# Copying a recurrent memory earlier on ScalarE, and adding overwritten matmuls at the stage boundaries of a four-stage network

### What is the reference?

```python
x = x + attention_with_memory(norm(x))   # stage a
x = x + experts_top4_plus_shared(norm(x))  # stage b
x = x + window_attention_ssm_mlp(norm(x))  # stage c
x = x + experts_top1(norm(x))            # stage d

def step(carry, inp):          # stage a, 16 segments of 32 tokens, 16 heads of 64
    mem, z = carry
    q_s, k_s, v_s, qn_s, kn_s = inp
    scores = jnp.einsum('bhnd,bhmd->bhnm', q_s, k_s) * SCALE
    scores = jnp.where(mask, scores, -jnp.inf)
    sdpa = jnp.einsum('bhnm,bhmd->bhnd', jax.nn.softmax(scores, axis=-1), v_s)
    sq = elu1(qn_s)
    num = jnp.einsum('bhnk,bhkv->bhnv', sq, mem)
    den = jnp.einsum('bhnk,bhk->bhn', sq, z)[..., None]
    out = beta * num / (den + 1e-06) + (1.0 - beta) * sdpa
    sk = elu1(kn_s)
    prev_v = jnp.einsum('bhnk,bhkv->bhnv', sk, mem) / jnp.einsum('bhnk,bhk->bhn', sk, z)[..., None]
    mem = mem + jnp.einsum('bhnk,bhnv->bhkv', sk, v_s - prev_v)
    return ((mem, z + sk.sum(axis=2)), out)

# stages b and d, for every expert e of 8 (b has a shared ninth one):
y[e] = silu(x @ Wg[e]) * (x @ Wu[e]) @ Wd[e]   # then weighted by the router and added
```

### What was edited?

In stage a ScalarE's `memory_out(n)` comes ahead of `softmax_exp(n)` and `exponential(n + 5)` in each step. In stages b, c and d TensorE gets matmuls whose results are written over later and read by nobody: in b and d 12 ahead of the first down product, and 6 and 8 around the wait of the last one; in c 8 ahead of the first transposes, 6 behind them, and 10 and 9 around the transposes ahead of the last MLP. Those of b, d and 14 of c have 512 columns.

```diff
+            def keep_busy(count, out_):
+
+                for _ in range(count):
+                    last = nc.tensor.matmul(out_, wgu_hi[:, 0, 0, 0], wgu_hi[:, 0:2, 0].rearrange("p e c i -> p e (c i)"), start=True, stop=True)
+
             def down(it, par, e):
 
                 k = slot(par, e)
+                if first_step(it) and e == 0:
+                    keep_busy(12, y_ps[:, 0:BT, :])
+                if last_step(it) and e == E - 1:
+                    keep_busy(6, gu_ps[:, 1 - k, 0])
                 pe.wait_ge(hlo_ready, it * E + e + 1)
+                if last_step(it) and e == E - 1:
+                    keep_busy(8, gu_ps[:, k, 0])
...
                     project_out(n + 5, 0)
+                memory_out(n)
                 softmax_exp(n)
                 exponential(n + 5)
                 split_hi(n)
-                memory_out(n)
                 o_hi(n - 1)
...
+            def keep_busy(count, out_):
+
+                for _ in range(count):
+                    nc.tensor.matmul(out_, wqk[0][:, 0, 0:P], wqk[0][:, 0], start=True, stop=True)
+
+            spare = s_ps[:, 0].rearrange("p h k -> p (h k)")
+            keep_busy(8, spare)
             for c in range(DC):
                 h_transposes(0, c)
+            keep_busy(6, spare)
             for a, m in ((0, 1), (0, 0), (1, 1), (1, 0)):
                 queries_keys(0, a, m)
...
+                if last_step(it):
+                    keep_busy(10, ab_ps[:, 0])
                 h2_transposes(it)
                 if not last_step(it):
                     values_gates(it + 1, 3)
+                else:
+                    keep_busy(9, ab_ps[:, 0])
                 mlp1(it, 0)
```

### What did one profiled run look like?

The page is one execution under the profiler, slowest core; times in us unless marked ns, Lnnn a source line. Parts: engine busy times, 40 slices in busy tenths (PEclk is TensorE's granted clock), DMA queues, the critical chain, the costliest instruction groups (busy, mean ns, idle before and its releaser), DMA issues. The chain is left out here.

```text
span 774.9 us, 19639 instructions; the slowest of 8 cores (769.7 to 774.9 us)
## 1 busy us (share of the span) xinstructions
PE 633.7 (82%) x8238; PEld 506.9 (65%) x8238; DVE 489.4 (63%) x1066; ACT 354.1 (46%) x763; POOL 252.8 (33%) x275
## 2 busy tenths in 40 slices
PE   4447779898897776898974899998999987788896
PEld 3446668787785666677763656676856656767685
DVE  3287776676767564869786465576276563355866
ACT  3526454545444213443440367753478753443521
POOL 1167323522422002332356155635036640123200
PEclk9769888998999988899995999999999998978999
DMA  8812111113111002900000000000000040000000
GB/s 200 254 34 57 36 43 37 31 31 70 31 30 44 3 17 77 335 14 2 1 0 1 0 1 1 2 2 0 1 2 1 2 169 1 1 0 1 0 28 28
DMA packets 11287, 30.77 MB, mean 40 GB/s; under 512 B 1856, under 2 KB 6720, under 8 KB 10304
## 3 DMA queue, kind: packets, MB, share of 16 engines
q1 hardware_dynamic: 11200, 29.53, 13.5%
HBM read 19.03 MB, written 2.10 MB: 27 GB/s over the span
## 5 line engine op out<-in xcount | busy, mean ns | idle before, releaser
L1695 POOL TENSOR_TENSOR c_prob<-c_prob,c_inv 128x512 f32<-128x512 f32 (+1 forms) x48 | 44.5, 931 | 83.1 <-DVE c_inv L2048 82.9
L1849 ACT ACTIVATE c_prob<-c_s_ps,c_nmax 128x256 f32<-128x256 f32 (+1 forms) x128 | 56.3, 446 | 31.6 <-DVE c_nmax L2040 31.3
L2040 DVE TENSOR_REDUCE c_nmax<-c_s_ps 128x2 f32<-128x512 f32 (+1 forms) x64 | 39.8, 622 | 43.7 <-PE c_s_ps L2291 43.5
L986 POOL TENSOR_TENSOR a_swap<-a_swap,a_consts 128x512 f32<-128x512 f32 x16 | 26.9, 1684 | 109.2 <-DMA a_swap<-a_raw 109.2
L76 PE MATMUL a_w_ps<-a_xT_hi,a_wqk_hi 128*128 128x256 f32 x128 | 42.9, 335 | 9.1 <-ACT a_raw L1040 4.9
L1373 PE MATMUL a_w_ps<-a_mem,a_sT 64*32 64x65 f32 x1856 | 27.1, 237 | 20.5 <-ACT a_mem L1065 16.9
L1373 PEld LDWEIGHTS a_w_ps<-a_mem,a_sT 64*32 64x32 f32 x1856 | 21.5, 111 | 28.5 <-ACT a_mem L1065 19.9
L77 PE MATMUL a_w_ps<-a_xT_hi,a_wqk_lo 128*128 128x256 f32 x128 | 39.9, 312 | 0.0
L78 PE MATMUL a_w_ps<-a_xT_lo,a_wqk_hi 128*128 128x256 f32 x128 | 39.7, 310 | 0.0
L2308 PE MATMUL c_t_ps<-c_consts,c_prob 128*128 128x128 f32 x224 | 38.4, 288 | 0.0
L76 PE MATMUL b_y_ps<-b_wd_hi,b_h_hi 128*128 128x256 f32 x72 | 22.3, 310 | 17.5 <-DVE stream L527 12.5
(11 more groups left out here) (371 smaller groups left out, 2118.2 us busy)
## 6 DMA issues: line engine op xcount, KB each, us to landing
a_swap<-a_raw SPq DMA_DIRECT2D x64, 128.0 KB, 2.3
b_wgu_raw<-ffn_wgu_d SPq DMA_DIRECT2D x1, 2304.0 KB, 22.9
a_wqk_raw<-attn_wqk_d SPq DMA_DIRECT2D x4, 512.0 KB, 8.0
c_w_raw<-attn_w SPq DMA_DIRECT2D x2, 1024.0 KB, 17.5
d_wgu_raw<-ffn_wgu_d SPq DMA_DIRECT2D x1, 2048.0 KB, 9.0
b_wd_raw<-ffn_wd_d SPq DMA_DIRECT2D x1, 1152.0 KB, 7.5
a_wv_raw<-attn_wv_d SPq DMA_DIRECT2D x2, 512.0 KB, 15.0
a_wo_raw<-attn_wo_d SPq DMA_DIRECT2D x2, 512.0 KB, 16.7
```

The lines of the kernel that those rows point to most:

```text
L986: nc.gpsimd.tensor_tensor(q_sw, q_sw, table(sin), ALU.mult)
L1695: return eng.tensor_tensor(p, p, inv[:, n % 4].unsqueeze(2).to_broadcast([P, 2, KB])[:, :, keys_], ALU.mult)
L1849: last = nc.scalar.activation(prob[:, n % 4, h, keys_of(i)], s_ps[:, n % 2, h, keys_of(i)], ACT.Exp, bias=nmax[:, n % 4, h:h + 1], accum_o ...
L2040: nc.vector.tensor_reduce(nmax[:, n % 4], s_ps[:, n % 2, :, keys_of(i)], AX.X, ALU.max, negate=True).then_inc(max_ready, 1)
```

### How long did it take before?

| | |
|---|---|
| median of 3 runs | 778.13 us (775.18 to 782.0) |
| profiled execution | 776.94 us |
| its span, slowest core | 774.9 us (cores: 769.7 to 774.9) |
| mean granted TensorE clock of the cores | 0.909 to 0.922 |
| busy TensorE / VectorE / ScalarE / GpSimd | 633.7 / 489.4 / 354.1 / 252.8 us |
| starts of two 512-column matmuls of stage b in sequence | 0.43 us apart at 312.86 us, 0.23 us apart at 314.09 us |

### What happened to the run time?

New time over old: 0.9843, so faster.

| | before | after |
|---|---|---|
| median | 777.45 us (775.18 to 782.0, 4 runs) | 764.85 us (763.66 to 765.9 but for one run) |
| profiled execution, its span | 776.94, 774.9 us | 763.8, 761.8 us |
| mean granted clock of the cores | 0.909 to 0.922 | 0.935 to 0.948 |

The ratio is 0.9843, 95% interval 0.9808 to 0.9877: by it the kernel is 12.2 us faster. One of the four runs of after, 818.8 us, had one die at a clock of 0.78; such runs count in the medians of this document (without it after's is 763.8 us) and are left out of every ratio.

What follows compares the result with a forecast made beforehand. Bounds: stage a's loop over VectorE, memory update and ScalarE's copy back to the recalls; at stage boundaries, TensorE's waits with a low clock behind them. Terms -8 - 4 - 2 + 3 = -11 us gave 767 us, range 758 to 775.

Steps and rivals of the forecast that it cites:

- ScalarE's earlier copy of the memory: Stage a: TensorE waited 16.9 us in seven waits for such copies; half was taken as coming back, -8 us.
- The clock at the boundary of b and c: 400 to 450 us, clock 0.76, about 24 us at 1.2 GHz; matmuls sparing a third would shorten work by 4 us.
- the 8 matmuls ahead of stage c's first transposes: Start of stage c: they may hold up the first transposes at the low clock, +1 us.
- The clock in b and around 640 us: In b behind a 3.8 us wait, and behind an idle barrier around 640 us that matmuls cannot fill: -2 us together.
- the 12 matmuls ahead of the first down product of b and of d: Stages b and d: they take 2.8 us each and mostly fall into later waits.
- The costs of the 6 and 8 matmuls at the end of b and of d: The 8 behind the last wait take 1.8 us, some 1 us on the path, twice: +2 us.
- The slower side: VectorE takes back all the copy's gain, clock unchanged, 54 matmuls bare at 0.23 us: +12 us, 790 us; slower 0.05.

### Why was the prediction right in the whole and wrong in its parts?

The prediction was 767 us (758 to 775), faster; the time is 764.85 us. It was a sum of terms, most of which have been measured by themselves. That the total was met is in part luck: two of the terms were wrong by several us and offset each other.

**ScalarE's earlier copy of the memory, forecast -8 us.** With only the copy moved ahead of the exponentials, the kernel took 769.93 us, ratio 0.9921, that is -6.1 us. Direction and order of size hold; the reason given for taking half of the 16.9 us did not. I had written that VectorE ends the loop next, late in the stage. It is ScalarE, and the gain is not late: the last two steps of stage a, which are the shortest, take 8.2 and 10.1 us before and after, while the step from the fifth to the sixth memory update went from 15.8 to 13.5 us and the one from the eleventh to the twelfth from 12.9 to 10.5 us (medians of the cores). TensorE's wait for the memory copy fell by 15.4 us and its wait for ScalarE's copy of the values grew by 12.3 us. A run with the copy behind only one of the two exponentials shows this most clearly: the wait for the memory fell by 8.4 us, and the kernel took 777.71 us, ratio 1.0007. What pays is the idle time of ScalarE that the copy fills: 0.97 us in the step whose timelines are compared, and 0.9 us in each of five of the 14 steps, 4.6 us in all. The rest of the 6.1 us was not traced to a cause. Some of it can be the clock, which is argued and not shown: over the 48 core traces with the late copy stage a ended at 298.4 us on average with 37.1 us at 1.2 GHz (counted from 60 us on), over the 16 with the early copy at 292.6 us with 28.6 us.

**The clock at the boundary of b and c, forecast -4 us, with +1 us for the 8 matmuls ahead of stage c's first transposes.** This step failed. With only the 14 matmuls at the start of stage c the kernel took 777.7 us, ratio 1.0010. I had turned a clock share of 0.76 in 50 us into 24 us at 1.2 GHz, and a third of that into work. The stretch was real (23.9 us), but TensorE was idle in half of it (busy 12.3 us), waiting for VectorE and for the barrier, and only 6.0 us of it lay over the dense matmuls of stage c. Stage c became 2.3 us shorter, and the 8 matmuls cost 2.1 us, not 1.

**The clock in b and around 640 us, forecast -2 us, and the 12 matmuls ahead of the first down product of b and of d, which were to fall mostly into later waits.** That they fall into later waits was right, and the size of the clock term was far too small. With only these 24 matmuls the kernel took 769.81 us, ratio 0.9906, that is -7.3 us, more than the 4.7 us (ratio 0.9940) of all 85 added matmuls together, though the intervals of the two ratios overlap. This is the second main cause of the result. They fill a wait of 3.8 us for VectorE's adds, which start by VectorE's own ranking work; the clock then stays up for the next products (2.5 us in stage d), and a collision of VectorE and GpSimd is put off (1.4 us in stage d). I had not looked for low clock behind that wait in stage d, where the waits for VectorE were 8.9 us and are now 2.9 us. The low clock around 640 us I had misread as a barrier between c and d that the matmuls cannot fill. It lies inside stage c, behind waits of 3.2 and 2.9 us for VectorE ahead of the last MLP; stage d begins at 672.5 us. The 19 matmuls there fill them and the clock stays at 1.00. No run has them alone: stage c took 247.7 us with them and the 14 at its start and 249.0 us with the 14 alone, so they take about 1 us off stage c, and what they do to stage d is open.

**The costs of the 6 and 8 matmuls at the end of b and of d, forecast +2 us.** Without those 28 matmuls the kernel with all the other matmuls and the late copy took 770.8 us (ratio 0.9935) against 771.27 us (0.9940) with them: no difference that can be measured. The end of stage d took 6.5 us in both and 5.4 us before. So in stage d the forecast 1 us was there with them. Without them another cost stood in its place: the clock fell to 1.2 GHz behind a wait of 2.25 us, behind which it held in the kernel before and in the one with the 24 alone. What the ends of stage b cost was not measured by itself.

**The slower side** was put at 54 bare matmuls. There are 85 of them (2 x 26 in b and d, 33 in c), all of 512 columns, so that rival's price was too low. It did not happen, and for its first condition, that VectorE takes back all the gain of the copy, the run of the copy alone stands against it.

So the main cause of the 12.2 us is twofold: about 6 us from the earlier copy in stage a, mostly by filling ScalarE's idle time, and about 6 us from TensorE's matmuls, of which the 24 at the first down products by themselves give 7.3 us. In the profiled executions everything behind stage a took 471.4 us before, 465.0 us with all 85 and 464.1 us with the 24 alone: the other 61 together gave nothing. The prediction met the total because an overrated clock term in stage c and an underrated one in b and d offset each other.

### What carries over to other kernels?

Where a wait ends with a copy on an engine and further waits for the same engine follow, moving the copy was worth only the idle time that the engine itself had in the loop: count the engine's own list from the same start to the last thing others need from it, and not the sum of one wait. Taking a low clock away is worth only what the dense work under it loses. Matmuls without a use paid where TensorE idled 3.8 us for a chain that doesn't depend on it and dense work followed at once; ahead of the transposes of a stage and at its end they paid nothing here. A matmul taken out or put in also moves the work behind it in time, and with that the clock can fall behind a wait behind which it held before; so look at the clock record of each variant before a block is called free or bare.

### What did the runs show of the hardware?

**The same wait, and another clock.** In stage d, TensorE's wait of 2.01 us for VectorE's adds has 3.4 us at 1.2 GHz behind it on all eight cores of the changed kernel (717.54 us on core 4), and none on any core with the 24 matmuls alone (719.05 us) or before. The wait of 2.25 us near the stage's end has it on all eight cores of the kernel without the matmuls at the ends of b and d, and on no core with the 24 alone or before. The length of the wait alone doesn't tell whether the clock falls.

**A third clock level.** In the profiled execution of the kernel with all matmuls and the late copy, every core shows a granted clock of 0.81 in stage b, where the kernels before and after have none. Its stretches, core 4:

```profile
308.00:316.00 8.00, 8.00 (x42) 6.71 (x42) 6.53 (x21) 3.21 (x6) 1.99 (x2) 1.00 1.01 297
316.00:332.00 16.00, 15.67 (x90) 14.02 (x89) 9.57 (x25) 8.72 (x16) 3.94 (x4) 0.84 0.37 130
```

It sets in while TensorE is busy all the time, not behind an idle stretch, and lasts 15.2 us on cores 4 to 7 and 6.4 to 7.5 us on cores 0 to 3. The 512-column matmuls there start 0.26 us apart instead of 0.23. That is the likely reason why stage b took 119.5 us in this run and 117.3 in the changed kernel. The kernel without the matmuls at the ends of b and d bears it out within one execution: cores 4 and 5, with 15.2 us at 0.81, took 118.8 and 118.9 us for stage b, and cores 6 and 7, with none, 116.6 and 116.9. The Trainium skill, page "TensorE: Matmul & The Clock Gate", section "Seeing it yourself", tells of a current limiter that takes a die to 13/16 of the clock once three of its cores run dense matmuls; 0.81 agrees with 13/16. The whole die was not taken in each case here: in the second kernel cores 4 and 5 had it, and 6 and 7 of the same die did not. How many busy cores it takes no run here shows. Filling idle time may call up this lower clock: of the four profiled executions with the 12 matmuls in stage b two show it (the kernel with all matmuls and the late copy, and the one without those at the ends of b and d), and of the four without them none does. That is too few executions to show that the matmuls are the cause.

**VectorE waits for GpSimd.** In stage d VectorE's 128x32 operation L477 takes 0.18 us alone and 1.01 us where GpSimd's L260 started 0.29 us earlier; it ends at 693.96 us, GpSimd's at 693.93. The Trainium skill, page "SBUF — State Buffer", section "Who interferes with whom", says that the two share a pair of ports, and that when VectorE runs in a mode that uses both of its ports, whichever of the two engines issues first has the pair for its whole instruction. These rows agree with the second engine waiting to the end of the first; in which mode L477 ran they don't show.
